# A two-hop graph layer: in the second hop, one operand of the large VectorE operations moved from SBUF to PSUM

### Which function is being tuned?

```python
def agg(ent, rel, head, tail, etype, fc_w, fc_b):
    a_input = concatenate([ent[head], ent[tail]], -1)
    e = leaky_relu(sum((a_input @ fc_w.T + fc_b) * rel[etype], -1), 0.2)
    exp_e = exp(e - segment_max(e, head)[head])
    alpha = exp_e / segment_sum(exp_e, head)[head]
    return segment_sum(ent[tail] * alpha[:, None], head) + ent

ent = x
for _ in range(2):
    ent = agg(ent, ...)
    ent = ent / maximum(norm(ent), 1e-12)
return layernorm(x + ent)
```

### What was edited?

Only hop 1 is touched. The decays, exponentials, row scales (`rd`, `rs`), means, the type mask, the first-end mask, the two seam rows, and the intermediate results `fa` and `via` are placed in PSUM banks that hop 1 does not otherwise use; `via` alternates with the SBUF tile `vv`. `fa` lies contiguous as (k, r) in PSUM, where it was written through a transposed view of `cap`. Four small copies and fills are done once between the hops.

```diff
+        flatT = psT[:, :, :].rearrange("p n x -> p (n x)")
+        held = flatT[:, 0:K * C].rearrange("p (k c) -> p k c", c=C)
+        held_A = flatT[:, 0:K * R].rearrange("p (k r) -> p k r", r=R)
+        held_typ = flatT[:, K * R:2 * K * R].rearrange("p (k r) -> p k r", r=R)
+        held_part = flatT[:, 1024 - CO - 1:1024]
...
+        held_ex = psM[:, 0:2 * K].rearrange("p (n k) -> p n k", n=2)
+        held_decay = psP[:, :, :].rearrange("p n x -> p (n x)")[:, 0:CO * (K + 1)].rearrange("p (c k) -> p c k", k=K + 1)
...
-                    sc_.activation(ex[:, :, :], dl[:, :, :], ACT.Exp).then_inc(s_exp, 1)
+                    ex_, decay_ = (ex[:, :, :], decay) if h == 0 else (held_ex, held_decay)
+                    sc_.activation(ex_, dl[:, :, :], ACT.Exp).then_inc(s_exp, 1)
...
-                link(ve.tensor_tensor(vv, agg, wide(rd[:, 0:K0], K0), ALU.mult))
-                ve.tensor_tensor(vv, vv, rowsH[:, :, 0:C], ALU.add).then_inc(s_sq, 1)
+                via, rd_, rs_, mean_ = (vv, rd, rs, mean) if h == 0 else (held[:, 0:K0, :], held_rd, held_rs, held_mean)
+                link(ve.tensor_tensor(via, agg, wide(rd_[:, 0:K0], K0), ALU.mult))
+                ve.tensor_tensor(vv, via, rowsH[:, :, 0:C], ALU.add).then_inc(s_sq, 1)
...
-                    link(ve.tensor_tensor(vv, vv, wide(rs[:, 0:K0], K0), ALU.mult))
-                    link(ve.tensor_tensor(vv, vv, rowsH[:, :, X0:W1], ALU.add))
+                    link(ve.tensor_tensor(via, vv, wide(rs_[:, 0:K0], K0), ALU.mult))
+                    link(ve.tensor_tensor(vv, via, rowsH[:, :, X0:W1], ALU.add))
...
-                        fa, la = (cap[:, n * R:(n + 1) * R, :].rearrange("p r k -> p k r") for n in range(2))
+                        fa, la = held_A, cap[:, 0:R, :].rearrange("p r k -> p k r")
...
-                    link(ve.tensor_tensor(sc[:, :, :], sc[:, :, :], typ[:, :, :], ALU.mult))
+                    link(ve.tensor_tensor(sc[:, :, :], sc[:, :, :], typ_[:, :, :], ALU.mult))
...
-                                          ex[:, 1:2, :].to_broadcast([P, CO, K]), ALU.mult))
-                    link(ve.tensor_tensor_scan(S[:, :, :].rearrange("p c k -> p (c k)"), decay[:, :, :].rearrange("p c k -> p (c k)"),
+                                          ex_[:, 1:2, :].to_broadcast([P, CO, K]), ALU.mult))
+                    link(ve.tensor_tensor_scan(S[:, :, :].rearrange("p c k -> p (c k)"), decay_[:, :, :].rearrange("p c k -> p (c k)"),
...
-                        fe = first_end[:, cc]
+                        fe = (first_end if h == 0 else held_end)[:, cc]
```

More of the change, by code:

```diff
@@ L240, in build_gnn @@
         seam_row = counts[:, 0:W1]
-        first_A = counts[:, W1:W1 + R]
         last_row = totals[:, 0:W1]
@@ L253, in build_gnn @@
         psK, psY = psR
+        flatT = psT[:, :, :].rearrange("p n x -> p (n x)")
[3 more added lines that the diff above has]
+        held_part = flatT[:, 1024 - CO - 1:1024]
+        small = flatT[:, 1024:1536]
+        held_end, small = small[:, 0:T], small[:, T:]
+        held_rd, held_rs, held_mean, held_iota, held_first, held_last = (
+            small[:, a:a + n] for a, n in ((0, K), (K, K), (2 * K, K), (3 * K, R), (3 * K + R, R), (3 * K + 2 * R, R)))
+        held_ex = psM[:, 0:2 * K].rearrange("p (n k) -> p n k", n=2)
+        held_decay = psP[:, :, :].rearrange("p n x -> p (n x)")[:, 0:CO * (K + 1)].rearrange("p (c k) -> p c k", k=K + 1)
+        assert K * C <= 1024 - CO - 1 and 3 * K + 3 * R + T <= 512
         s_src = sem("heads_loaded")
@@ L859, in chunk @@
                     act.wait_ge(s_dl, e0 + j + 1)
-                    sc_.activation(ex[:, :, :], dl[:, :, :], ACT.Exp).then_inc(s_exp, 1)
+                    ex_, decay_ = (ex[:, :, :], decay) if h == 0 else (held_ex, held_decay)
+                    sc_.activation(ex_, dl[:, :, :], ACT.Exp).then_inc(s_exp, 1)
                     act.wait_ge(s_exp, h * NCH + j + 1)
-                    sc_.copy(decay[:, :, 1:K + 1], ex[:, 0:1, :].to_broadcast([P, CO, K])).then_inc(s_ex, 1)
+                    sc_.copy(decay_[:, :, 1:K + 1], ex_[:, 0:1, :].to_broadcast([P, CO, K])).then_inc(s_ex, 1)
                     if nodes:
@@ L1222, in _, with finish_norm @@
             ve.tensor_copy(digitsT[:, :, 1, :], psR[1][0:T // 4, :].rearrange("q (c p) -> q c p", p=P)).then_inc(s_digc, 1)
-            def finish_norm(K0, root):
+            def finish_norm(K0, root, root_to):
                 dve.wait_ge(s_sqd, root)
@@ L1229, in finish_norm @@
                 link(ve.tensor_scalar(rs[:, 0:K0], rs[:, 0:K0], 1e-12, None, ALU.max))
-                link(ve.reciprocal(rs[:, 0:K0], rs[:, 0:K0]))
+                link(ve.reciprocal(root_to[:, 0:K0], rs[:, 0:K0]))
             def finish(h, K0, b, rowsH, root, pr, agg, meanwhile, free):
                 vv = v[:, 0:K0, :]
-                link(ve.tensor_tensor(vv, agg, wide(rd[:, 0:K0], K0), ALU.mult))
-                ve.tensor_tensor(vv, vv, rowsH[:, :, 0:C], ALU.add).then_inc(s_sq, 1)
+                via, rd_, rs_, mean_ = (vv, rd, rs, mean) if h == 0 else (held[:, 0:K0, :], held_rd, held_rs, held_mean)
+                link(ve.tensor_tensor(via, agg, wide(rd_[:, 0:K0], K0), ALU.mult))
+                ve.tensor_tensor(vv, via, rowsH[:, :, 0:C], ALU.add).then_inc(s_sq, 1)
                 if h == 0:
@@ L1239, in finish @@
                 meanwhile[0]()
-                finish_norm(K0, root + 1)
+                finish_norm(K0, root + 1, rs_)
                 if h == 0:
@@ L1246, in finish @@
                 else:
-                    link(ve.tensor_tensor(vv, vv, wide(rs[:, 0:K0], K0), ALU.mult))
-                    link(ve.tensor_tensor(vv, vv, rowsH[:, :, X0:W1], ALU.add))
+                    link(ve.tensor_tensor(via, vv, wide(rs_[:, 0:K0], K0), ALU.mult))
+                    link(ve.tensor_tensor(vv, via, rowsH[:, :, X0:W1], ALU.add))
                     free()
-                    link(ve.tensor_reduce(mean[:, 0:K0], vv, AX.X, ALU.add))
-                    link(ve.tensor_scalar(mean[:, 0:K0], mean[:, 0:K0], 1.0 / C, None, ALU.mult))
-                    ve.tensor_tensor(vv, vv, wide(mean[:, 0:K0], K0), ALU.subtract).then_inc(s_sq, 1)
+                    link(ve.tensor_reduce(mean_[:, 0:K0], vv, AX.X, ALU.add))
+                    link(ve.tensor_scalar(mean_[:, 0:K0], mean_[:, 0:K0], 1.0 / C, None, ALU.mult))
+                    ve.tensor_tensor(vv, vv, wide(mean_[:, 0:K0], K0), ALU.subtract).then_inc(s_sq, 1)
                     meanwhile[1]()
@@ L1258, in finish @@
                     dve.wait_ge(s_rt, root + 2)
-                    link(ve.reciprocal(rs[:, 0:K0], rs[:, 0:K0]))
-                    link(ve.tensor_tensor(rowO[:, b, 0:K0, 0:C], vv, wide(rs[:, 0:K0], K0), ALU.mult))
+                    link(ve.reciprocal(rs_[:, 0:K0], rs[:, 0:K0]))
+                    link(ve.tensor_tensor(rowO[:, b, 0:K0, 0:C], vv, wide(rs_[:, 0:K0], K0), ALU.mult))
             def nothing():
@@ L1288, in chunk @@
                         hots(*look)
-                    link(ve.tensor_tensor(typ[:, :, :], iota_r[:, :].unsqueeze(1).to_broadcast([P, K, R]),
+                    typ_, iota_ = (typ, iota_r) if h == 0 else (held_typ, held_iota)
+                    ex_, decay_, rd_, part_ = (ex, decay, rd, part) if h == 0 else (held_ex, held_decay, held_rd, held_part)
+                    link(ve.tensor_tensor(typ_[:, :, :], iota_[:, :].unsqueeze(1).to_broadcast([P, K, R]),
                                           wide(type_f[:, cc], K, R), ALU.is_equal))
@@ L1294, in chunk @@
                     else:
-                        fa, la = (cap[:, n * R:(n + 1) * R, :].rearrange("p r k -> p k r") for n in range(2))
-                        last_A = last_row[:, A0:A0 + R]
-                        link(ve.tensor_tensor(fa, first_A.unsqueeze(1).to_broadcast([P, K, R]), wide(in_first[:, cc], K, R), ALU.mult))
-                        link(ve.tensor_tensor(la, last_A.unsqueeze(1).to_broadcast([P, K, R]), wide(in_last[:, cc], K, R), ALU.mult))
+                        fa, la = held_A, cap[:, 0:R, :].rearrange("p r k -> p k r")
+                        link(ve.tensor_tensor(fa, held_first.unsqueeze(1).to_broadcast([P, K, R]), wide(in_first[:, cc], K, R), ALU.mult))
+                        link(ve.tensor_tensor(la, held_last.unsqueeze(1).to_broadcast([P, K, R]), wide(in_last[:, cc], K, R), ALU.mult))
                         link(ve.tensor_tensor(fa, fa, la, ALU.add))
@@ L1319, in chunk @@
                     link(ve.tensor_tensor(XI[:, :, 1:K + 1], Tl[:, :, 0:CO].rearrange("p k c -> p c k"),
-                                          ex[:, 1:2, :].to_broadcast([P, CO, K]), ALU.mult))
-                    link(ve.tensor_tensor_scan(S[:, :, :].rearrange("p c k -> p (c k)"), decay[:, :, :].rearrange("p c k -> p (c k)"),
+                                          ex_[:, 1:2, :].to_broadcast([P, CO, K]), ALU.mult))
```

(17 more changed lines are left out.)

### What did one profiled run look like?

How to read it: one execution, slowest core, us unless ns; L and a number is a source line. 1 busy time by engine, 2 the same in 40 slices (tenths; PEclk the granted TensorE clock), 3 DMA queues, 4 the chain that set the end, 5 groups by cost and what they waited for, 6 DMA issues and landing times. The chain is left out here.

```text
span 3011.3 us, 22273 instructions
## 1 busy us (share of the span) xinstructions
PE 1105.4 (37%) x4597; PEld 837.9 (28%) x4597; DVE 1843.3 (61%) x3677; ACT 881.8 (29%) x1636; POOL 1744.5 (58%) x1607
## 2 busy tenths in 40 slices
PE   4688601422323323132333443433334433333410
PEld 4577501311212212121221332222222222222210
DVE  6967853634554536464464467766757776666775
ACT  2333223624454435453352121111111111111111
POOL 1000065754766656565666327776757777777776
PEclk8555555555555555555555556565655666556655
DMA  3455423634555435554465242222222222222220
GB/s 94 121 154 146 121 54 74 142 75 94 103 106 114 101 79 117 99 118 87 91 122 117 53 127 69 64 77 63 77 61 76 68 60 79 66 58 79 54 54 13
DMA packets 138049, 265.66 MB, mean 88 GB/s; under 512 B 82010, under 2 KB 89323, under 8 KB 130836
## 3 DMA queue, kind: packets, MB, share of 16 engines
q1 hardware_dynamic: 87588, 205.51, 26.9%
q0 software_dynamic: 50416, 59.64, 10.7%
HBM read 141.54 MB, written 128.15 MB: 90 GB/s over the span
## 5 line engine op out<-in xcount | busy, mean ns | idle before, releaser
L554 POOL DMA_INDIRECT area<-tail,gi x784 | 804.7, 1026 | 313.7 <-issue 241.2
L554 POOL DMA_INDIRECT area<-head,gi x392 | 430.5, 1098 | 379.1 <-DVE gi L1109 255.0
L602 POOL DMA_INDIRECT out<-area,place x392 | 493.5, 1259 | 119.5 <-issue 119.5
L741 PE MATMUL psR<-area,row_t 128*98 128x512 f16 (+1 forms) x896 | 302.2, 519 | 644.1 <-DVE area L1157 283.4
L1319 DVE TENSOR_TENSOR XI<-area,ex 128x910 f32<-128x910 f32 x56 | 106.1, 1894 | 568.1 <-ACT decay L862 455.4
L741 PEld LDWEIGHTS psR<-area,row_t 128*98 128x98 f16 x896 | 157.4, 184 | 783.5 <-issue 476.5
L651 PE MATMUL psP<-V,vT 65*125 65x40 f32 (+1 forms) x1586 | 316.1, 387 | 157.9 <-issue 60.6
L651 PEld LDWEIGHTS psP<-V,vT 65*125 65x125 f32 (+1 forms) x1586 | 308.8, 303 | 176.8 <-ACT vT L802 66.6
L643 PE MATMUL psT<-ident,area 128*65 128x128 f32 x393 | 90.3, 420 | 681.7 <-issue 555.4
L643 PEld LDWEIGHTS psT<-ident,area 128*65 128x65 f32 x393 | 80.2, 228 | 702.2 <-issue 702.2
L845 ACT ACTIVATE area<-iota_h,half_hi 128x392 f16<-128x392 f16 x392 | 237.5, 606 | 0.2 <-issue 0.2
(11 more groups left out here) (268 smaller groups left out, 2382.1 us busy)
## 6 DMA issues: line engine op xcount, KB each, us to landing
rows<-area SPq DMA_DIRECT2D x28, 1183.0 KB
area<-rows SPq DMA_DIRECT2D x28, 1183.0 KB
tail<-area SPq DMA_DIRECT2D x50, 637.5 KB
area<-tail_digits SPq DMA_DIRECT2D x28, 896.0 KB
tail<-area SPq DMA_DIRECT2D x28, 595.0 KB
area<-tail SPq DMA_DIRECT2D x25, 637.5 KB
head<-area SPq DMA_DIRECT2D x25, 630.0 KB
area<-tail,gi POOLq DMA_INDIRECT x784
```

The source lines that it names most:

```text
L554: pool.indirect_dma_start(out=to[:, b, k, 0:tab.shape[1]], out_offset=None, in_=tab, in_offset=bass.IndirectOffsetOnAxis(ap=gi[:, b, n, k: ...
L602: pool.indirect_dma_start(out=out, out_offset=bass.IndirectOffsetOnAxis(ap=place[:, b, k:k + 1].bitcast(U32), axis=0), in_=rowO[:, b, k, 0 ...
L741: last = te.matmul(psR[g % 2][0:HH, 0:w], row_t[:, n, c, :], hot_lo[:, c, 4 * g * P:4 * g * P + w], start=c == 0 and n == 0, stop=c == HB ...
```

### How fast was the old version?

| what | value |
|---|---|
| median of 3 runs | 3045.09 us (3039.95 to 3047.41) |
| profiled execution: its own time, its span | 3013.54 us, 3011.3 us |
| VectorE (DVE) busy | 1843.3 us, 61% |
| GpSimd (POOL) busy | 1744.5 us, 58% |
| TensorE (PE) busy | 1105.4 us, 37% |
| ScalarE (ACT) busy | 881.8 us, 29% |
| DVE / POOL busy from 2300 to 2950 us | 453.17 us / 487.95 us of 650 us |
| first gather of hop 1 | at 1792.34 us |

### What was expected?

VectorE was taken to set hop 1's pace, with GpSimd nearly full. 8 us in the last three chunks plus 29 us over 26 chunks, minus 2 us for copies, gave 35 us saved: 3010 us, range 2945 to 3055 us.

### Faster or slower?

Run time went up by 2.5%.

| | kernel before | changed kernel |
|---|---|---|
| median | 3042.54 us (10 runs) | 3118.10 us (10 runs) |
| ratio | | 1.0252, 95% interval 1.0212 to 1.0292 |
| profiled execution, its span | 3013.54, 3011.3 us | 3140.28, 3138.3 us |
| hop 1, from its first gather to the end | 1219 us | 1334 us |

The change makes the kernel 2.5% slower.

What follows compares the result with a forecast made beforehand.

Steps and rivals of the forecast that it cites:

- GpSimd's saving is off the path: Hop 1: of about 4 us saved per chunk on writes, most only makes GpSimd wait longer for indices.
- The size of GpSimd's saving: Hop 1's indirect writes: mean falls from 1271 to 980 ns, so 14 writes save about 4 us per chunk.
- Equal element rate in PSUM and SBUF: VectorE in hop 1: elements pass at the same rate, so little gain was expected from them.
- two operations shorter: VectorE's score sum in hop 1 becomes contiguous: two operations fall from about 650 to 450 ns, 0.4 us per chunk.
- Stalls of 0.7 us a chunk before the product XI and its neighbours: VectorE in hop 1: stalls before XI and its neighbours go, about 0.7 us per chunk on average.
- The last three chunks: End of hop 1, no lookup and GpSimd work queued: GpSimd's faster writes count there, an estimated 8 us.
- The way to the other side: Hop 1: VectorE's small SBUF operations stall, PSUM results arrive later; 1.5 us more per chunk, 3084 us; chance of slower 0.18.

### Why was the prediction wrong?

The prediction was 3010 us, faster by 35 us; measured were 3118.10 us against 3042.54 us, 2.5% slower. The main cause: the change stopped VectorE from holding GpSimd's indirect writes back, so these came every 1.29 us instead of every 1.58 us, and signals from TensorE, and register operations in VectorE's own queue, came late while the writes streamed. In the profile VectorE's idle time ahead of its selections from PSUM (four a chunk, of the rows that TensorE looks up) rose from 17.0 to 149.3 us, more than the whole loss. Putting the pace of the writes back to 1.58 us with all operands left in PSUM brought the ratio to the kernel before from 1.0255 to 1.0023; by the medians of all launches it brought back about half, 48 of 90 us. With 13 of 14 writes left out of each kernel no difference shows clear of the spread (2759.55 us with the change, 2741.08 us without).

Point by point:

- **GpSimd's saving is off the path: this step failed.** The prediction took VectorE for the pace-setter, since GpSimd sometimes waited for indices, and concluded that a faster GpSimd would only wait longer. It saw that VectorE waited 10.60 us at a chunk's end for something that it called "not GpSimd", and did not ask what. It was the signal that TensorE had finished the look-up, and much of that wait was due to the writes: with 13 of 14 writes left out of the kernel before it fell from 216.1 to 115.0 us in the launch. So GpSimd's rate was on the path all along, with the wrong sign: writing faster makes VectorE wait longer. GpSimd did wait longer for indices, 287 us in the launch where it had been 72.5, as the other side of this. The waits for indices that the prediction read as coming in every second chunk came 9 times in the 28 chunks of hop 1.
- **The size of GpSimd's saving was right.** Forecast were 980 ns a write, measured 986. In the kernel before 124 of 392 writes took over 1.3 us; in the changed kernel none did; with the product XI and the scan alone put back in SBUF, 46 did. The Trainium skill, page "SBUF — State Buffer", section "SBUF: two separate sides", says that a VectorE operation with two SBUF inputs and a GpSimd operation that reads SBUF take one shared port pair in turn, the one that starts first holding it to its end. The trace agrees with it in these counts.
- **Equal element rate in PSUM and SBUF, two operations shorter: right.** The operations that gained a contiguous operand fell from 652 to 457 and from 635 to 449 ns; operations of 896 elements took 1092 to 1094 ns before and 1088 to 1096 ns after. VectorE's busy time fell by 8.9 us, where 0.4 us for each of 26 chunks, about 10 us, had been forecast.
- **Stalls of 0.7 us a chunk before the product XI and its neighbours were to go: the size was wrong, and their reason.** They were taken for waits behind GpSimd. XI's idle time in hop 1 fell only from 47.6 to 39.5 us, 0.3 us a chunk where 0.7 us was forecast for XI and its neighbours. The gaps between VectorE's small operations are, at least in good part, register operations in its queue that take 0.7 us instead of 0.04; there are more of them after the change (226, 168 us) than before (125, 86 us).
- **The last three chunks were to gain 8 us; they lost 20.** From the last sum to the end it took 120.7 us before (2890.6 to 3011.3) and 141.1 us after (2997.2 to 3138.3; again 141.1 in the second profile of the changed kernel). There VectorE's linked operations each waited about 1 us for the operation before, while GpSimd wrote.
- **The way to the other side** was named as linked operations that see their predecessor later, at 1.5 us a chunk and 3084 us. That happened, but not because the result lies in PSUM: operations with results in SBUF were late as well, and the kernel with one write in 14 shows next to none of it (12 slow queue operations where there were 226). And the larger part, the selections, 132 us over 25 chunks or 5.3 us each, was not in it.

What stays open: why indirect writes in close succession delay these signals was not tested; the runs show only that they do, and not in every stretch. Putting XI and the scan alone back in SBUF did not help (1.0621 on a chip on which the whole change was not timed), so a short hold moves the waits between the four selections rather than removing them. By the median of all its launches the kernel with spaced writes is still 1.4% slower than before, so a second cost of the change, of up to about half of the loss, can't be excluded. That dense writes do harm only together with PSUM operands was not tested by a run; against it stands that in the kernel before, too, 14 of 19 register operations at the seventh to ninth unheld write in a row were slow (46 of 53 after the change), where it was 74 of 474 at the first to third.

### What carries over to other kernels?

Before an engine is freed from contention, ask what its faster work collides with: here the contention throttled a stream of scattered writes, and that was worth more than the time it cost GpSimd. A wait whose releaser the profile can't name is not a constant; compare the semaphore's update with the end of the work that should have sent it. Where one engine's queue issues many small indirect DMAs, time the kernel with most of them left out before tuning the engines around it: here that was worth about 4.5% for both kernels, with the work of writing itself gone as well.

### What did the runs show of the hardware?

- While GpSimd issued indirect writes every 1.29 us, the second group of matmuls of a chunk signalled its completion 15.9 us after the last of them had started, on average; with one write in 14 left it was 2.6 us. In the kernel before it was already 14.4 us, hidden because VectorE made its selection 2.5 us after it on average.
- Register operations and waits in VectorE's queue took about 0.04 us or, during and up to some 5 us after the writes, about 0.7 or 1.4 us. During the writes of the changed kernel 52% of them were slow, during its gathers 1 of some 520. With a write every 1.74 us, in another series of runs, none was. The share grew with the number of writes in close succession, from 17% at the first three to 87% at the seventh to ninth.
- The second operand in PSUM, and results written there, changed the length of no VectorE operation by more than some 15 ns at equal layout: 896 elements took 1088 to 1096 ns, where it had been 1092 to 1094.
